# P times V with the exponentials as stationary operand, a ones column behind V, and the mask of twelve heads on GpSimd

**Trace summary.** How to read it: one execution, slowest core, us unless ns; L and a number is a source line. 1 busy time by engine, 2 the same in 40 slices (tenths; PEclk the granted TensorE clock), 3 DMA queues, 4 the chain that set the end, 5 groups by cost and what they waited for, 6 DMA issues and landing times.

```text
span 2353.7 us, 32921 instructions; the slowest of 8 cores (2346.6 to 2353.7 us)
## 1 busy us (share of the span) xinstructions
PE 2253.0 (96%) x11522; PEld 1065.7 (45%) x11522; DVE 1282.7 (54%) x1886; ACT 779.8 (33%) x1009; POOL 168.3 (7%) x304
## 2 busy tenths in 40 slices
PE   3999999899999999999899999999999999999998
PEld 2544444344444444444444444454444444544443
DVE  4646776555765556665247993464256425642503
ACT  4624334344343444444522222231123212211211
POOL 0000000000000000000100011000000000000000
PEclk9999999999999999999999999999999999999999
DMA  9577777855447555577446645223422342234221
GB/s 237 145 167 213 211 220 226 227 146 148 134 147 177 143 156 150 145 193 196 107 157 226 199 160 178 72 74 133 164 77 69 127 165 72 83 112 146 72 72 72
DMA packets 101104, 348.21 MB, mean 148 GB/s; under 512 B 11952, under 2 KB 28368, under 8 KB 94160
## 3 DMA queue, kind: packets, MB, share of 16 engines
q1 hardware_dynamic: 64512, 201.36, 27.2%
q0 software_dynamic: 36432, 144.74, 22.8%
HBM read 329.27 MB, written 50.33 MB: 161 GB/s over the span
## 4 chain that ended last, share of the span: by engine, by line
PE 84%; DMA 5%; DVE 5%; issue 3%; ACT 2%; DVEq 1%; ACTq 1%; SPq 0%; POOL 0%; POOLq 0%
PE psB L928 16%; PE psA L1177 13%; PE psA L1158 12%; PE psB L937 9%; PE psB L1158 7%; PE psB L1177 5%; PE psA L1124 5%; DMA wbuf<-wffl 4%; PE psB L1032 4%; PE psB L1035 4%; PE psA L1002 3%; PE psB L1124 2%; PE psT L1096 2%; PE psB L944 1%; ACT kh L793 1%
## 5 line engine op out<-in xcount | busy, mean ns | idle before, releaser
L813 ACT ACTIVATE pt<-psA,negC 128x1024 bf16<-128x1024 f32 (+1 forms) x320 | 313.8, 982 | 452.3 <-PE psA L1002 256.6
L1177 PE MATMUL psA<-wst,q2fm 128*128 128x512 fp8e4 x1536 | 336.6, 379 | 0.0
L1158 PE MATMUL psA<-wst,q1fm 128*128 128x512 fp8e4 x1280 | 280.2, 379 | 0.0
L928 PE MATMUL psB<-y_fm,wk 128*128 128x512 bf16 x1024 | 240.9, 383 | 18.3 <-DVE y_fm L515 8.3
L928 PE MATMUL psB<-y_fm,wq 128*128 128x512 bf16 x1024 | 241.9, 385 | 9.1 <-DVE qh L526 4.7
L937 PE MATMUL psB<-wv,y_fm 128*128 128x512 bf16 x1024 | 239.0, 379 | 4.0 <-DVE qh L526 4.0
L1177 PEld LDWEIGHTS psA<-wst,q2fm 128*128 128x128 bf16 x1536 | 149.0, 98 | 175.3
L1158 PEld LDWEIGHTS psA<-wst,q1fm 128*128 128x128 bf16 x1280 | 124.9, 98 | 150.2
L550 DVE TENSOR_REDUCE wst_c<-wbuf 128x1 f32<-128x1024 f32 x128 | 152.7, 1212 | 57.9 <-DMA wbuf<-wffl 57.8
L1032 PE MATMUL psB<-pt,ones_bf 128*128 128x512 bf16 (+3 forms) x640 | 170.7, 349 | 8.7 <-ACT pt L813 6.0
L1002 PE MATMUL psA<-qh,kh 128*128 128x512 bf16 (+3 forms) x640 | 179.0, 350 | 0.0
(11 more groups left out here) (118 smaller groups left out, 2313.2 us busy)
## 6 DMA issues: line engine op xcount, KB each, us to landing
wbuf<-wffl SPq DMA_DIRECT2D x256, 512.0 KB, 4.7
wst<-t_sp POOLq DMA_DIRECT2D x128, 512.0 KB, 4.7
xt<-x SPq DMA_DIRECT2D x16, 1024.0 KB, 12.8
t_sp<-tq SPq DMA_DIRECT2D x128, 128.0 KB, 2.5
xr<-x POOLq DMA_DIRECT2D x16, 1024.0 KB, 6.5
out<-hb SPq DMA_DIRECT2D x16, 1024.0 KB, 4.2
wk<-wkl POOLq DMA_DIRECT2D x16, 512.0 KB, 9.4
wq<-wql POOLq DMA_DIRECT2D x16, 512.0 KB, 13.3
```

Of the source, the lines that this page charges most:

```text
L813: e.activation(out=p_t[g % 3][:, 0:w], in_=S2[g % 2][:, 0:w], func=ACT.Exp, bias=negC[:, hd:hd + 1], scale=1.0).then_inc(exp_done, 1)
L928: mm = e.matmul(bank, w[:, c * 128:(c + 1) * 128], y1_fm[:, c * S + r * 512:c * S + (r + 1) * 512], start=(c == 0), stop=(c == DC - 1))
L1158: mm = e.matmul(ffn_bank(gu), q1fm[:, c * 512 + t * 128:c * 512 + (t + 1) * 128], wslice(si, c % 8), start=(c == 0), stop=(c == DC - 1))
L1177: mm = e.matmul(ffn_bank(gu), q2fm[c // 16][:, (c % 16) * 512 + t * 128:(c % 16) * 512 + (t + 1) * 128], wslice(si, c % 8), start=(c == 0) ...
```

**Starting point.**

| | us |
|---|---|
| time, median of 3 runs | 2356.74 |
| profiled execution, its own time | 2355.27 |
| span of its slowest core (page and rows) | 2353.7 |
| spans of the other cores | 2346.6 to 2353.7 |
| TensorE busy with matmuls | 2253.0 |
| VectorE busy | 1282.7 |
| ScalarE busy | 779.8 |
| GpSimd busy | 168.3 |

**Reference program.**

```python
def attn(X):                       # S = D = 2048, H = 16, d_head = 128
    Q = (X @ Wq.T + bq) * scale    # split into heads; K likewise; V without scale
    scores = where(causal, Q K^T, -inf)
    out = softmax(scores) @ V      # heads side by side: (B, S, D)
    return out @ Wo.T + bo

x = x + layernorm(attn(layernorm(x)))
x = x + layernorm(ffn(layernorm(x)))   # ffn: act_quant, weight_quant, relu squared, twice
```

**Change tried.** Sums and P times V become one product. The exponentials of 128 keys and 128 queries are the stationary tile, and V with a column of ones behind it (129 columns) is moved through: the output has queries on the partitions, 128 features and the sum. Two such 129-column outputs share a PSUM bank, three banks take turns (the bank of the sums is gone). VectorE divides by the sum, with a reciprocal of two columns and a product in place of ScalarE's logarithm and exponential. The output is stored token-major and read again for the O-projection, where TensorE turns it by 16 transposes per 128 tokens and ScalarE copies the result to SBUF; the first two tiles are turned during the last head. In heads 0 to 11 the causal mask is no longer a matmul onto the scores: GpSimd multiplies the diagonal 128x128 tiles of the exponentials by a triangle of ones. The stores of the output have pieces of 512 bytes, one store per two heads.

```diff
+    def o_bank(k):
+        return BANK[4 + k % 3]
+    def o_view(k):
+        return o_bank(k)[:, 0:258].rearrange("p (s f) -> p s f", f=129)
...
# gpsimd_prog
         def o_store(hq):
             hd, qb = divmod(hq, 4)
-            e.wait_ge(o_evac, hq + 1)
-            e.dma_start(out=o_sp[qb, :, hd * 512:(hd + 1) * 512], in_=ot[qb][:]).then_inc(o_spilled[qb], 16)
+            if hd % 2 == 0:
+                return
+            e.wait_ge(o_evac, 2 * hq + 2)
+            e.dma_start(out=o_sp[4 * qb:4 * qb + 4, :, (hd - 1) * 128:(hd + 1) * 128].rearrange("s p f -> p s f"),
+                        in_=ot[qb][:].rearrange("p (s f) -> p s f", f=256)).then_inc(o_spilled[qb], 16)
+        def obn_load(i):
+            e.wait_ge(o_spilled[i // 4], 8 * H)
+            if i >= 4:
+                e.wait_ge(otr_mm, 2 * (i - 3))
+            e.dma_start(out=obn[i % 4][:], in_=o_sp[i]).then_inc(obn_ld[i % 4], 16)
+        def masks(hd, qb):
+            for i in DIAG[2 * qb:2 * qb + 2]:
+                g = hd * NU + i
+                e.wait_ge(exp_done, g + 1)
+                for kt, q0, n, off in unit_parts(*UNITS[i]):
+                    pc = p_t[g % 3][:, off:off + 128]
+                    mm = e.tensor_tensor(out=pc, in0=pc, in1=tri[:], op=ALU.mult)
+                mm.then_inc(mask_done, 1)
...
         for hd in range(H):
+            if hd < HMASK:
+                masks(hd, 0)
+            if hd >= 1:
+                o_store(4 * hd - 1)
...
             if hd + 2 < H:
                 wkq_load(hd + 2)
...
             for qb in range(4):
...
+                if qb >= 1 and hd < HMASK:
+                    masks(hd, qb)
+                if qb < 3 or hd == H - 1:
+                    o_store(4 * hd + qb)
...
# vector_prog
-        def o_out(hq):
+        def o_out(hq, half):
             hd, qb = divmod(hq, 4)
-            e.wait_ge(rec_done, hq + 1)
...
-            e.tensor_tensor(out=ot[qb][:], in0=o_bank(hq), in1=rcp_t[hq % 2][:], op=ALU.mult).then_inc(o_evac, 1)
+            k = 2 * hq + half
+            e.wait_ge(pv_mm, hd * NU + UNITS.index((qb, 2 * qb + half)) + 1)
...
+            r = rcp[:, 2 * half:2 * half + 2]
...
+            e.reciprocal(out=r.rearrange("p (s f) -> p s f", f=1), in_=o_view(k)[:, :, 128:129])
+            e.drain()
+            dst = ot[qb][:].rearrange("p (s f) -> p s f", f=256)
+            e.tensor_tensor(out=dst[:, 2 * half:2 * half + 2, (hd % 2) * 128:(hd % 2 + 1) * 128],
+                            in0=o_view(k)[:, :, 0:128],
+                            in1=r.rearrange("p (s f) -> p s f", f=1).to_broadcast([128, 2, 128]),
+                            op=ALU.mult).then_inc(o_evac, 1)
...
                 if i in FIRST and hq >= 1:
-                    o_out(hq - 1)
+                    o_out(hq - 1, 1)
+                if i in LAST:
+                    o_out(hq, 0)
...
# scalar_prog
-        def reciprocal(hq):
...
+        def otr_out(i, half):
+            e.wait_ge(otr_mm, 2 * i + half + 1)
+            if i >= 4:
+                e.wait_ge(at_mm, 4 * (i - 3))
+            e.activation(out=obt[i % 4][:, half * 1024:(half + 1) * 1024].rearrange("p (c f) -> p c f", f=128),
+                         in_=otr_bank(i, half), func=ACT.Identity, bias=0.0, scale=1.0).then_inc(otr_evac, 1)
...
# tensor_prog, scores
-                              qh[hd % 2][:, qb * 512 + q0:qb * 512 + q0 + n], start=True, stop=(p < 2 * qb))
-                if p >= 2 * qb:
+                              qh[hd % 2][:, qb * 512 + q0:qb * 512 + q0 + n], start=True,
+                              stop=(p < 2 * qb or hd < HMASK))
+                if p >= 2 * qb and hd >= HMASK:
                     mm = e.matmul(S2[g % 2][:, off:off + 128], ident[:], neg_tri[:], start=False, stop=True)
...
# tensor_prog, sums and P times V
             e.wait_ge(exp_done, g + 1)
...
-            for kt, q0, n, off in unit_parts(qb, p):
-                e.matmul(sum_bank(hq)[:, q0:q0 + n], ones_bf[:], p_t[g % 3][:, off:off + n],
-                         start=(kt == 0), stop=(kt == 2 * ns - 1))
-            for kt, q0, n, off in unit_parts(qb, p):
-                mm = e.matmul(o_bank(hq)[:, q0:q0 + n], v[:, kt * 512 + hl * 128:kt * 512 + (hl + 1) * 128],
-                              p_t[g % 3][:, off:off + n], start=(kt == 0), stop=(kt == 2 * ns - 1))
+            if i in DIAG and hd < HMASK:
+                e.wait_ge(mask_done, 8 * hd + DIAG.index(i) + 1)
...
+            for half in range(2):
+                k = 2 * hq + half
+                if i in FIRST and k >= 3:
+                    e.wait_ge(o_evac, k - 2)
+                for kt, q0, n, off in unit_parts(qb, p):
+                    for s in range(max(2 * half, q0 // 128), 2 * half + 2):
+                        mm = e.matmul(o_view(k)[:, s % 2, :],
+                                      p_t[g % 3][:, off + s * 128 - q0:off + (s + 1) * 128 - q0],
+                                      v_heads(hd // 4, kt)[:, hd % 4, 0:129],
+                                      start=(kt == 0 and s % 2 == 0), stop=(kt == 4 * qb + s and s % 2 == 1))
             mm.then_inc(pv_mm, 1)
...
# tensor_prog, O-projection
+        def o_transposes(i, half, q1_jobs):
...
+            for c in range(8):
+                mm = e.transpose(out=otr_bank(i, half)[:, c, :],
+                                 in_=obn[i % 4][:, (8 * half + c) * 128:(8 * half + c + 1) * 128], identity=ident[:])
+            mm.then_inc(otr_mm, 1)
...
         for i in range(NT):
+            e.wait_ge(otr_evac, 2 * i + 2)
             for r in range(4):
...
                 for c in range(H):
-                    mm = e.matmul(BANK[n % 6], ob[(i // 4) % 2][:, c * 512 + (i % 4) * 128:c * 512 + (i % 4 + 1) * 128],
+                    mm = e.matmul(BANK[n % 6], obt[i % 4][:, c * 128:(c + 1) * 128],
                                   wo[r][:, c * 512:(c + 1) * 512], start=(c == 0), stop=(c == H - 1))
                 mm.then_inc(at_mm, 1)
+                if r == 1 and i + 2 < NT:
+                    for half in range(2):
+                        o_transposes(i + 2, half, 2 * sum(k + 2 < i for k in Q1_AT))
```

More of the change, by code:

```diff
@@ L34 @@
 LAST = {UNITS.index((qb, 2 * qb + 1)): qb for qb in range(4)}
+DIAG = [i for i, (qb, p) in enumerate(UNITS) if p >= 2 * qb]
+HMASK = 12
 WU = 1024
@@ L44 @@
 Q1_PUT = ((0, 3), (1, 1), (1, 3), (2, 1))
+VST = 130
+O_TR_AT = {14: 0, 15: 1, 16: 2, 17: 3}
 NORM_AT = (7, 8, 9, 10, 13, 14, 16, 17)
@@ L101, in build_core @@
     x2_sp = nc.dram_tensor("x2_sp", [S, D], BF16, kind="Internal").ap()
-    o_sp = nc.dram_tensor("o_sp", [4, 128, H * 512], BF16, kind="Internal").ap()
+    o_sp = nc.dram_tensor("o_sp", [NT, 128, D], BF16, kind="Internal").ap()
     t_sp = nc.dram_tensor("t_sp", [32, 128, SLW], F8, kind="Internal").ap()
@@ L117, in build_core @@
     ident = sbuf("ident", [128, 128], BF16)
+    tri = sbuf("tri", [128, 128], BF16)
     neg_tri = sbuf("neg_tri", [128, 128], BF16)
@@ L127, in build_core @@
     nmx = sbuf("nmx", [128, 2 * H])
+    rcp = sbuf("rcp", [128, 4])
     cap = sbuf("cap", [128, H])
@@ L150, in build_core @@
     rs4 = sbuf("rs4", [128, 4])
-    base = nc.sbuf_usable_end - 206848
+    base = nc.sbuf_usable_end - 207360
     base -= base % 64
@@ L156, in at @@
     def at(name, off, width, dt=F32):
+        if off > 98304 - 64:
+            off += 512
         return nc.alloc_sbuf_tensor_at(name, [128, width], dt, offset=base + off)
@@ L160, in build_core @@
     wv = at("wv", 65536, DC * 512, BF16)
-    vg = [at("vg0", 81920, NT * 512, BF16), at("vg1", 98304, NT * 512, BF16)]
+    vg = [at("vg0", 81920, NT * 4 * VST, BF16), nc.alloc_sbuf_tensor_at("vg1", [128, NT * 4 * VST], BF16, offset=base + 98560)]
     kh = [at(f"kh{i}", 114688 + 4096 * i, S, BF16) for i in range(2)]
@@ L166, in build_core @@
     p_t = [at(f"pt{i}", 163840 + 2048 * i, 1024, BF16) for i in range(3)]
-    rcp_t = [at(f"rcp{i}", 169984 + 2048 * i, 512) for i in range(2)]
-    ot = [at(f"ot{i}", 174080 + 1024 * i, 512, BF16) for i in range(4)]
+    ot = [at(f"ot{i}", 169984 + 2048 * i, 1024, BF16) for i in range(4)]
     sq = [at(f"sq{i}", 178176 + 1024 * i, 512, BF16) for i in range(4)]
@@ L180, in build_core @@
           at("wo2", 147456, DC * 512, BF16), at("wo3", 0, DC * 512, BF16)]
-    ob = [at(f"ob{i}", 32768 + 16384 * i, H * 512, BF16) for i in range(2)]
+    obn = [at(f"obn{i}", 32768 + 4096 * i, D, BF16) for i in range(4)]
+    obt = [at(f"obt{i}", 49152 + 4096 * i, D, BF16) for i in range(4)]
     at_f = [at(f"at_f{i}", 114688 + 8192 * i, D) for i in range(2)]
@@ L207, in build_core @@
     PROJ = BANK[7]
[L209 to L213, removed]
+    def o_bank(k):
+        return BANK[4 + k % 3]
+    def o_view(k):
+        return o_bank(k)[:, 0:258].rearrange("p (s f) -> p s f", f=129)
     bq_ld = sem("bq_ld")
     bk_ld = sem("bk_ld")
+    mask_done = sem("mask_done")
     iota_done = sem("iota_done")
@@ L241, in build_core @@
     pv_mm = sem("pv_mm")
-    sum_read = sem("sum_read")
```

(142 more changed lines are left out.)

**Outcome.** Change in run time: -0.31%.

The changed kernel takes 2348.56 us (median of 6 runs), against 2357.04 us for the kernel before: a ratio of 0.9969 with a 95% interval of 0.9958 to 0.998. One of the six runs of the changed kernel and two of the six of the kernel before were in a slower state, in which a die shows a lower granted clock, and the ratio leaves them out. The medians differ by 8.5 us (about 7 by the ratio), where 88 were forecast.

What follows compares the result with a forecast made beforehand. TensorE was taken as the attention stage's limit: 112 us saved plus 10.8 for masks, less 14.4 for transposes, is net 108; less 5, 10 and 5, 88 remain: 2268 us, 2243 to 2312 in 8 of 10 cases.

Steps and rivals of the forecast that it cites:

- 88 were forecast: Whole kernel: 88 us of saving remain after all deductions, giving 2268 us.
- net 108 of TensorE: Whole kernel: 112 us from products and sums plus 10.8 from mask matmuls, less 14.4 for transposes, leave TensorE.
- a product with a fresh stationary tile and 129 columns costs as much as a transpose: Attention, P times V with sums: 136 load-and-129-column pairs per head at 0.056 us, 7.7 us in place of 14.7.
- The strongest way to slower: Attention: loads of fresh exponentials not hidden, 2,176 pairs take 339 us, not 235; about 2465 us; slower by over 2%: 0.04.
- the turning of the output costs 14.4 us: Attention output for the O-projection: 256 added transposes cost TensorE 14.4 us.
- So what leaves TensorE should leave the time: Attention: TensorE, busy 193.41 of 200 us, is the limit; its savings shorten the time unless another engine or DMA takes over.
- 20 were deducted: Attention: savings not arriving, about 5 us in head 15, 10 for DMA, 5 for divisions and GpSimd masks.
- The deduction for the DMA: Heads 0 to 4: DMA, already 0.78 busy, must do the same in a tenth less time; 10 us lost.
- The 5 us for the divisions and the GpSimd masks: Attention: VectorE's changed division and masks before the exponentials' use cost only 5 us, as projections of 1.7 us or more intervene.
- The 5 us for the last head: Head 15: no projections beside it, waits up to 0.86 us for exponentials; about 5 us of the saving stay there.

**Why the prediction was wrong.**

The main cause: in the attention stage TensorE was busy 95% of the time, but only just ahead of VectorE, with its weight work and the loads for it, and of the evictions, so that most of what it saved became idle time. The change took 95.0 us of busy time from TensorE there and added 73.3 us of idle time: its waits for norms grew from 13.6 to 45.2 us, and those for the eviction of K, Q and V from 23.2 to 53.2. The stage became 21.6 us shorter (1043.5 to 1021.8 us), the O-projection 14.7 us longer, and the kernel 8.5 us faster. The control shows that this isn't peculiar to the change: when 104 us of sum matmuls were left out of the kernel before, with nothing else altered, only 44 us came of it. The same change is worth 54.5 us (2323.3 to 2268.8) when VectorE handles an eighth of the feed-forward weights and an eighth is loaded. So 46 of the 100 us that are missing from the net 108 of TensorE are owed to the weight sums, the quantization and their stream of loads; no run divides the 46 between VectorE's work and the loads.

By heads, in the profiled executions, twelve of the sixteen became 2.8 to 4.6 us shorter, where 7 to 8 us left TensorE in each; heads 0, 8, 12 and 15 became longer, by 8.0, 0.8, 10.5 and 2.4 us.

Point by point:

- That a product with a fresh stationary tile and 129 columns costs as much as a transpose, 0.056 us, was right: eight of them take 0.45 us in the trace of the changed kernel. The strongest way to slower, loads that aren't hidden, did not happen.
- That the turning of the output costs 14.4 us was close: the O-projection grew by 14.7 us, and by 14.5 between the two kernels with an eighth of the weight work and loads, though it holds 224 of the 256 transposes, 12.6 us at the price taken.
- "So what leaves TensorE should leave the time" is the step that failed: of 108 us net, 20 were deducted, and 100 did not arrive. It rested on mean busy shares, 193 of 200 us against 120 for VectorE, and on waits of 13.4 us for norms; the waits for the projections' evictions, 23.2 us in the kernel before, had no term. Such shares tell which engine is the limit now, not how far off the next one is. VectorE works in order: in a unit that takes TensorE about 2.8 us (669.21 to 672.04 us in the changed kernel) it may have a norm reduction (0.68 us), an eviction (0.81), a square (0.42) and a quantization (2.03), 3.9 us together, and a late weight block holds up all that stands behind it (6.39 us once in head 12). That a slower TensorE absorbed these peaks is a reading of the traces; what supports it is that with VectorE's weight work cut to an eighth and the loads left as they were, the norm waits of the changed kernel fell from 45.2 to 15.9 us and its time from 2348.6 to 2297.0.
- The deduction for the DMA, 10 us in heads 0 to 4, was the right idea and too small: some 39 us left TensorE there, and those five heads fell only from 349.6 to 343.8 us, by 5.8, while VectorE's waits for the weight blocks of the sums grew from 57.8 to 74.7 us. It also left out head 12, which was to gain and became 10.5 us longer (61.5 to 72.0 us).
- Not foreseen at all: the change reorders GpSimd's loads. Weights are issued in a bunch at heads 0 and 12, and the stream of feed-forward weights is late behind them. Putting these loads back to their time brought 9.4 us (2339.2 us), nearly all of it in head 0.
- The 5 us for the divisions and the GpSimd masks: with GpSimd's loads back to their time, the masks alone are worth nothing that could be seen either way (2340.0 us with all masks on TensorE against 2339.2). The divisions add 31 us of instructions to VectorE (128 reciprocals of 0.163 us and 128 products of 0.425, 75.3 us, for 64 products of 0.689, 44.1 us); what that costs was not tried by itself, and neither was what else sets the change, with its loads back to their time, 12.8 us behind the kernel with most sums left out (2339.2 less 14.5 for the O-projection, against 2311.9). In the profiled executions this difference lies in heads 12 and 13 (8.6 us) and in the last head (3.9 us); in heads 12 and 13 VectorE there waits 12.8 us for weight blocks, against 3.9 in the kernel with most sums left out. The cause stays open.
- The 5 us for the last head were too few by 4.4: it went from 30.6 to 33.0 us where about 2 us were to be gained. TensorE waited 7.4 us there for exponentials (4.4 before) and 3.1 us for the output of the first tile to come back from memory, at a mean granted clock of 0.84 (1.00 before).

Of the 108 us that were to leave TensorE net, 54 are missing even when VectorE's weight work and its loads are cut to an eighth in both kernels. The traces of that pair show where part of them is: in the attention stage TensorE is idle 31.2 us more (30.5 to 61.7), 18.5 of it in waits for K, Q and V to leave the one PSUM bank of the projections (19.5 to 38.0). A matmul's record also lasts 0.16 us beyond its pace (0.38 against 0.216 us), so that short waits pass as busy time. No run tested this part. The Trainium skill, "Perfetto Trace Analysis", section "Matmuls", wants independent groups to rotate through different PSUM banks so that the eviction of one overlaps the matmuls of the next. This kernel has one bank there, and its 38.0 us of waits fit the advice; no run rotated the banks.

**What to carry to other kernels.**

A busy share of 95% on TensorE said here which engine was the limit, not by how much. Before counting a saving, add up, unit by unit, what the next engine must do in order within the shorter unit, with its waits for DMA, and look at every single-buffered bank whose eviction was hidden behind the work that goes. When work moves to a queue that also issues loads, look at when those loads will now start. A cheap control is to leave the work out of the old kernel and see what comes of it.

**What the runs showed of the hardware.**

- A 128x128 load of fresh bf16 data and a matmul of 129 columns went at 0.056 us per pair, with eight in a row: 0.45 us from the first start to the start of the next instruction (kernel after; the record itself is longer):

```profile
669.21 0.62 PE L1092 MATMUL psB<-vg,pt 128*128 128x129 bf16 x8
669.66 0.38 PE L1006 MATMUL psB<-sq,ones_bf 128*128 128x512 bf16 x1
```

  The Trainium skill, "TensorE: Matmul & The Clock Gate", section "Back-to-back issue gap", gives about 81 ns for a load and a matmul of 128 columns in a sustained stream; here eight pairs took 56 ns each, and the measurement decides.
- A wait can cost more than its length. In head 12, after a wait of 6.44 us, the mean granted clock from 989.02 to 992.10 us was 0.57, most of that stretch at the lower of its two levels (1.2 GHz of 2.4), and 8 matmuls of 512 columns took 2.75 us instead of 1.89; from 992.50 us on it was 1.00. Over head 12 the mean granted clock was 0.87, and over the whole span of the slowest core 0.985 against 0.993 before. As an estimate, at most about 19 us more were lost to the clock (0.015 of 2348.4 us less 0.007 of 2353.7): it is a bound, since TensorE was waiting in part of that time anyway.
- GpSimd's product of 128x128 bf16 took 0.53 us in the mean, and 192 of them made 97.0 us.
